# Linear attention: a level's two value halves together, key transposes behind them, next tile's first scores last

**Profiler page.** How to read it: one execution, slowest core, us unless ns; L and a number is a source line. 1 busy time by engine, 2 the same in 40 slices (tenths; PEclk the granted TensorE clock), 3 DMA queues, 4 the chain that set the end, 5 groups by cost and what they waited for, 6 DMA issues and landing times.

```text
span 847.2 us, 23535 instructions
## 1 busy us (share of the span) xinstructions
PE 568.2 (67%) x9972; PEld 421.5 (50%) x9972; DVE 609.4 (72%) x1216; ACT 341.1 (40%) x857; POOL 334.2 (39%) x379
## 2 busy tenths in 40 slices
PE   5899999899999999998978898944000000000776
PEld 3688888566766666666665554742000000000665
DVE  4378885577777767776176444689999899998787
ACT  2667677223232332230331112276654454443134
POOL 4479975022131210102100022024878778878210
PEclk9999999899999999999886999976555555555578
DMA  5100000000000000000000310000000000000001
GB/s 192 23 8 14 15 16 14 3 3 3 15 3 4 15 3 3 4 3 3 2 2 0 80 23 0 2 2 1 0 0 0 0 0 0 0 0 0 2 1 50
DMA packets 8072, 10.82 MB, mean 13 GB/s; under 512 B 1296, under 2 KB 5648, under 8 KB 7840
## 3 DMA queue, kind: packets, MB, share of 16 engines
q1 hardware_dynamic: 7968, 9.33, 4.2%
HBM read 6.15 MB, written 1.08 MB: 9 GB/s over the span
## 4 chain that ended last, share of the span: by engine, by line
PE 51%; DVE 24%; issue 15%; POOL 6%; ACT 4%; DMA 1%; SPq 0%; DVEq 0%; POOLq 0%
PE PS L616 8%; PE PS L589 5%; PE PS L367 4%; PE PS L339 4%; PE PS L521 3%; PE PS L353 3%; PE PS L756 3%; DVE arena L672 3%; PE PS L608 2%; PE PS L769 2%; PE PS L525 2%; DVE arena L1306 2%; DVE arena L1314 2%; PE PS L770 2%; DVE arena L661 2%
## 5 line engine op out<-in xcount | busy, mean ns | idle before, releaser
L672 DVE TENSOR_TENSOR arena<-PS,C 128x512 f32<-128x512 f32 x160 | 102.9, 685 | 61.8 <-PE PS L589 61.0
L973 PE MATMUL PS<-arena 64*64 64x8 f32 x112 | 8.4, 256 | 196.9 <-DVE arena L1358 192.9
L1090 ACT ACTIVATE arena<-arena 128x128 f32<-128x128 f32 x256 | 81.8, 390 | 94.7 <-DVE arena L1314 94.7
L973 PEld LDWEIGHTS PS<-arena 64*64 64x64 f32 x112 | 7.1, 213 | 199.6 <-DVE arena L1326 194.4
L616 PEld LDWEIGHTS PS<-arena 128*64 128x64 f32 x2560 | 86.1, 137 | 24.2 <-issue 20.6
L616 PE MATMUL PS<-arena 128*64 128x18 f32 x2560 | 92.6, 211 | 0.0
L723 POOL TENSOR_TENSOR arena<-arena 128x256 f32<-128x256 f32 x16 | 11.7, 730 | 205.1 <-DVE arena L692 205.1
L1176 POOL TENSOR_TENSOR arena<-arena 128x1024 f32<-128x1024 f32 x32 | 75.2, 2349 | 42.1 <-DVE arena L1314 42.1
L439 POOL TENSOR_TENSOR arena<-arena 128x512 f32<-128x512 f32 x64 | 66.2, 1040 | 28.5 <-DVE arena L422 27.3
L589 PE MATMUL PS<-arena 32*64 32x256 f32 x1280 | 55.5, 403 | 6.7 <-DVE arena L672 5.8
L545 ACT ACTIVATE arena<-PS 128x256 f32<-128x256 f32 (+1 forms) x48 | 16.7, 348 | 106.3 <-PE PS L521 106.3
(11 more groups left out here) (249 smaller groups left out, 1352.5 us busy)
## 6 DMA issues: line engine op xcount, KB each, us to landing
W<-wpack SPq DMA_DIRECT2D x1, 2532.5 KB, 10.1
arena<-arena SPq DMA_DIRECT2D x128, 16.0 KB
arena<-carry_in SPq DMA_DIRECT2D x4, 512.0 KB, 7.8
X<-x SPq DMA_DIRECT2D x4, 256.0 KB, 3.6
out<-X SPq DMA_DIRECT2D x4, 256.0 KB, 2.3
C<-cpack SPq DMA_DIRECT2D x1, 273.0 KB, 5.4
wkv<-wkT SPq DMA_DIRECT2D x1, 64.0 KB, 10.0
wkv<-wvT SPq DMA_DIRECT2D x1, 64.0 KB, 10.3
```

Of the source, the lines that this page charges most:

```text
L672: e.tensor_tensor(AT[n % 4].rearrange("p (b h t) -> p b h t", b=2, h=4), PS[:, b0:b0 + 2, 0:256].rearrange("p b (h t) -> p b h t", h=4), t ...
L1090: e.activation(Ra[:, cols], Rs[(t - 1) % 4][:, cols], ACT.Copy, scale=alp[:, t, h:h + 1]).then_inc(l_Ra, 1)
```

**Starting point.**

| what | us |
|---|---|
| time, median of 3 (lowest, highest) | 853.53 (849.95, 854.03) |
| profiled execution, time / span | 849.24 / 847.2 |
| stretch of one tile, 238.10 to 253.40 | 15.30 |
| in it busy: PE, DVE, ACT, POOL | 14.78, 11.17, 4.30, 3.48 |
| granted TensorE clock in it | 1.00 |

**Reference program.**

```python
def step(carry, inp):
    s_kv, s_k = carry
    qc, kc, vc = inp
    kv_c = jnp.einsum('bhcd,bhce->bhcde', kc, vc)
    kv_scan = jnp.cumsum(kv_c, axis=2)
    out = jnp.einsum('bhcd,bhde->bhce', qc, s_kv) + jnp.einsum('bhcd,bhcde->bhce', qc, kv_scan)
    norm = ...   # the same sums with k alone
    out = out / jnp.maximum(norm, EPS)
    return ((s_kv + kv_c.sum(axis=2), s_k + kc.sum(axis=2)), out)
...
for lvl in range(num_levels):
    block = 2 ** (lvl + 1)
    k_lvl = causal_block_mean(k, block) @ haar_Wk[lvl].T
    v_lvl = causal_block_mean(v, block) @ haar_Wv[lvl].T
    glob = glob + scale_w[lvl] * chunked_causal_linear_attention(q, k_lvl, v_lvl, chunk=chunk_size)
```

**Modification.** In the loop over a tile's levels both value halves now stand together at every level. The transposes of `prep_pe` 3 come behind both halves of level 3 (before: between them), those of `prep_pe` 4 behind both halves of level 4 (before: ahead of them). The next tile's first scores come after the loop, behind all values and `prep_pe` 4 (before: between the two halves of level 4). VectorE's and ScalarE's programs are as they were.

```diff
                 for l in range(LV):
-                    if l != 3 and j + 1 < NT:
+                    if l < 3 and j + 1 < NT:
                         prep_pe(e, j + 1, l)
                     if l + 1 < LV:
                         scores(j, l + 1)
                     values(j, 2 * l)
-                    if l == 3 and j + 1 < NT:
-                        prep_pe(e, j + 1, 3)
-                    if l + 1 == LV and j + 1 < NT:
-                        e.wait_ge(d_kT, 2 * j + 4)
-                        scores(j + 1, 0)
                     values(j, 2 * l + 1)
+                    if l >= 3 and j + 1 < NT:
+                        prep_pe(e, j + 1, l)
                     if l == 1:
                         state(j, 1)
+                if j + 1 < NT:
+                    e.wait_ge(d_kT, 2 * j + 4)
+                    scores(j + 1, 0)
```

**Outcome.** Run time went up by 0.62%.

| what | us |
|---|---|
| changed kernel, median of 10 (lowest, highest) | 857.07 (854.61, 859.09) |
| kernel before beside it, median of 10 (lowest, highest) | 851.21 (848.18, 854.50) |
| ratio, 95% interval | 1.0062 (1.0043 to 1.008) |
| profiled execution after, span | 855.0 (before 847.2) |

The change makes the kernel slower, by about 5.3 us (851.21 x 0.0062; the two medians differ by 5.9). The forecast was 864.5 us with a range from 859 to 869: the direction was right, the size too large.

What follows compares the result with a forecast made beforehand. The prediction took each linear-attention tile to be bound by a chain from TensorE through ScalarE and VectorE and back. Scores 0.75 us later at each of 15 tile ends add 11 us, giving 864.5 us, range 859 to 869.

Steps and rivals of the forecast that it cites:

- the next tile's first scores start later: End of each linear-attention tile: the scores start 0.75 us later, delaying masks, finish, state scaling and so TensorE.
- The 8.0 us that the prediction took for TensorE's wait: Linear-attention stage before the change: TensorE waits for VectorE's state scaling, 8.0 us over 15 tiles.
- values 9 (the last half of level 4), no longer behind the scores, gives nothing back: Tile end: masks, finish and state scaling start only after the scores, so TensorE waits that much longer; gain none.
- The length of a tile end: From end of values 6 to next scores: 3.03 us after, 2.18 before, less 0.1 saved, so 0.75 us more.
- the saving of halves that follow each other without a wait: TensorE at the tile end: value halves run back to back save perhaps 0.1 us.
- three halves at 0.58: Chain behind values 6 after the change: values 7 (0.58 us) and values 8 and 9 (1.16 us) in a row.
- The other terms: Same chain after: four transposes 0.60 us, last transpose 0.33, bare last copy 0.28, hand-over some 0.08.
- the whole growth of the stage: Linear-attention stage: 15 tile ends at 0.75 us each, 11 us, all added to the kernel's time.
- The rival named in the prediction: State-scaling wait has slack that swallows the late scores; kernel ends at 848 us; chance of faster 0.06.
- 0.4 us a tile from the first copy hidden and the halves joined: The rival's gain at each tile end: bare first copy (about 0.2 us of wait) and joined halves, some 0.4 us.

**Why the prediction was right in direction and too large.**

**The main cause of the slowdown is as predicted: the next tile's first scores start later, and VectorE's order turns that delay into a wait of TensorE.** VectorE does the masks of those scores, then the second `finish` of the old tile (its division for levels 3 and 4), then the state scaling (0.91 us), and TensorE needs the last for the second half of its carried-state matmuls. With the change the scores start 3.32 us behind the start of values 6 (the first value half of level 3) instead of 2.70. A tile became 0.62 us longer, 15.95 instead of 15.33, and 0.57 of that is a longer wait for the state scaling. TensorE's idle time in front of those matmuls rose from 0.7 to 9.7 us, and that of its weight loads from 8.0 to 16.0, over 15 tiles. (The 8.0 us that the prediction took for TensorE's wait are those of the weight loads, which run beside matmuls; from start to start the wait cost 0.28 us a tile end before and 0.85 after.) With VectorE doing the second `finish` ahead of the masks, and TensorE's new order kept, those waits are gone and the kernel took 845.35 us instead of 857.07. With only the scores moved behind the last value half, and the transposes left in place, TensorE did the same work and waited for no further copy, and a tile still took 15.79 us instead of 15.33, again with 0.57 more at the state scaling.

The Trainium skill ("Trainium Architecture — The Big Picture", section "What this means for kernel authors") calls the engines independent processors, one of which does not block another unless a semaphore is put between them. The traces agree: TensorE's program was the same in the kernel of 857.07 us and that of 845.35, and 11.7 us of its time hung on the order of another engine's program.

**That values 9 (the last half of level 4), no longer behind the scores, gives nothing back: right.** The stretch from the scores to the carried-state matmuls became 0.57 us shorter, and the one behind it 0.57 us longer.

**The length of a tile end, forecast as 0.75 us more, was mis-sized: it is 0.62.** The step that failed is the saving of halves that follow each other without a wait, put at 0.1 us. Behind values 6 the prediction counted three halves at 0.58, or 1.74 us. In the trace values 6 and 7 take 0.99 us together (starts 231.19 to 232.18), of which values 6 took 0.52 before (227.99 to 228.51), and values 8 and 9 take 1.04 (232.77 to 233.81). That is 0.47 + 1.04 = 1.51, so joining saves 0.23, and the missing 0.13 is the whole difference. The other terms came out: four transposes 0.59, last transpose with bare copy and hand-over 0.70. Here a sum of separate rows overstated TensorE's work where groups of the same kind came to follow each other. Over 15 ends, the first of which grew by more, this is (0.75 - 0.64) x 15 = 1.7 us.

**That the whole growth of the stage (15 x 0.75 us in the prediction) appears in the time was wrong: some came back behind the stage.** Of the 9.6 us in the stage 1.6 came back right behind it, in the stretch that computes the gate: from the last L692 of the linear stage to the first L1776 there were 419.8 - 398.0 = 21.8 us before and 428.2 - 408.0 = 20.2 after. TensorE ran part of it at the lower of its two clock levels before, and not after. In windows of 4 us (busy time of PE, PEld, DVE, ACT and POOL, then the granted clock, DMA share, GB/s), before:

```profile
400.00:404.00 4.00, 2.31 (x54) 2.22 (x56) 0.00 (x0) 0.60 (x1) 4.00 (x5) 0.86 0.00 0
404.00:408.00 4.00, 4.00 (x40) 2.22 (x38) 0.00 (x0) 2.38 (x3) 1.81 (x5) 0.71 0.00 0
```

and after:

```profile
408.00:412.00 4.00, 1.63 (x23) 1.28 (x23) 0.42 (x1) 0.00 (x0) 3.32 (x5) 1.00 0.00 0
412.00:416.00 4.00, 4.00 (x71) 2.58 (x68) 0.00 (x0) 2.57 (x4) 3.78 (x6) 1.00 0.00 0
```

The same 64 small transposes took 3.09 us there before and 2.28 after, and the two matmuls behind them 1.90 and 1.12, which is the 1.6 us. Second traces of both kernels show it again (21.8 and 20.2). The length of the stage does not explain it: with level 3 alone joined the stage was as long (241.0 us), and the clock fell there and the stretch took 21.6. With VectorE's other order it fell too (21.8), and with only the scores moved it did not (20.2). The cause stays open.

**The starting point was too high.** The forecast started from 853.53 us, the median of three runs; ten runs (those three among them) gave 851.21, and ten, eleven and nineteen others 849.27, 849.72 and 849.74. Single runs of this kernel spread from 846.14 to 854.50 us. The median of three lay 2.3 to 4.3 us above those of more runs, beside an effect of 5 to 8.

Together: 864.5 - 857.07 = 7.4 us of miss, of which 2.3 are the start (853.53 - 851.21), 1.7 the tile end and 1.6 the gate stretch; 1.8 us are left. They are probably spread between runs, as the first ten runs of the kernel before came out high, but this is not shown. Over all runs of the two kernels the medians are 849.8 us (50 runs) and 857.3 (16 runs), a cost of 7.5 us, near the 9.6 - 1.6 = 8.0 of the traces. Against these the miss is 7.2 us, of which 3.7 are the start, 1.7 the tile end and 1.6 the gate stretch, and 0.2 are left.

**The rival named in the prediction, that a slack at the state scaling swallows the late scores and the kernel ends at 848 us, did not occur.** There was no slack: TensorE had waited there before the change too, for 0.28 us a tile end. With VectorE's other order the kernel does end near that time (845.35 us), but not for the reason given, 0.4 us a tile from the first copy hidden and the halves joined. The rival left out that the last copy then lies bare, where TensorE stands idle for 0.37 us. From values 6 to the next tile's first values TensorE took 7.21 - 0.28 = 6.93 us without its wait before, and 6.97 (226.32 to 233.29) with both orders changed. The gain is the old wait gone, and not less work on TensorE.

**What to carry to other kernels.**

When an operation moves behind others on one engine, follow its result through the fixed program of the engine that consumes it: everything that stands behind it there moves too, also work that does not need it. Where the move makes something ready earlier (here values 9, and so the second `finish`), reorder the consumer as well; the same TensorE order cost 0.6% with the old order of VectorE and was 0.5% faster than the start with the new one. What VectorE's new order would give beside TensorE's old one was not run. Where only a small effect is forecast, take the base from more than three runs.

**What the runs showed of the hardware that was not expected.**

TensorE's granted clock fell to half inside this stage in three of the four traces with a longer tile and none with a shorter one. The last waits of TensorE before the falls were only 0.3 to 0.9 us long, and the first trace of the changed kernel has such waits in every tile without a fall. With the scores alone moved, windows of 4 us at the end of the stage:

```profile
392.00:396.00 4.00, 3.12 (x78) 1.26 (x76) 3.32 (x8) 0.00 (x0) 0.80 (x2) 0.73 0.02 4
396.00:400.00 4.00, 4.00 (x63) 2.95 (x62) 1.40 (x3) 0.00 (x0) 0.85 (x2) 0.50 0.00 0
400.00:404.00 4.00, 4.00 (x100) 3.12 (x98) 2.27 (x5) 0.00 (x0) 0.00 (x0) 0.50 0.01 4
```

There TensorE stayed at 0.50, that is 1.2 instead of 2.4 GHz, until about 414 us although it was busy almost throughout, and from the last L661 to the last L692 it took 411.6 - 395.0 = 16.6 us instead of 398.0 - 387.1 = 10.9: 5.7 us for one fall. With level 3 alone joined the clock fell twice, from 246.5 to 253.2 us and from 393.2 to 396.7. The first of these in windows of 5 us:

```profile
245.00:250.00 5.00, 4.51 (x91) 3.37 (x92) 2.96 (x8) 0.71 (x2) 0.12 (x1) 0.65 0.02 3
250.00:255.00 5.00, 5.00 (x61) 3.07 (x60) 1.91 (x3) 1.30 (x4) 3.36 (x5) 0.66 0.00 0
```

The traces of the kernel before (two) and of VectorE's other order show 1.00 from 160 to 396 us. The first trace of the changed kernel shows it too, up to the end of its stage, and the second one fall. The Trainium skill ("TensorE: Matmul & The Clock Gate", section "A second HAM failure mode: psum-queue depth-cycling") describes a kernel in which frequent short pauses of TensorE between groups of matmuls made its clock swing between the two levels. The pauses here, of 0.3 to 0.9 us, fit that, but no run shows them to be the cause: VectorE's other order kept waits of 0.34 and 0.37 us in each tile and had no fall. Seven traces are too few to say how often it happens.
